# The first two quads on eight token tiles, with the transposes of the other eight between their products

### Which function is being tuned?

```python
def reference(x, Wq, bq, Wk, bk, Wv, bv, Wo, bo, SU_ug, SU_dp, Wscale_ug, Wscale_dp, W_up, W_gate, W_down):
    # x (8, 2048, 2048); W_up, W_gate (8192, 2048); W_down (2048, 8192)
    xn = layernorm(x)
    q, k, v = xn @ Wq.T + bq, xn @ Wk.T + bk, xn @ Wv.T + bv
    kv = cumsum((elu(k) + 1) * v, axis=1)
    s = ((elu(q) + 1) * kv * SCALE) @ Wo.T + bo
    u = fwht(xn * SU_ug) / 64
    up, gate = u @ W_up.T * (Wscale_ug[:8192] * 64), u @ W_gate.T * (Wscale_ug[8192:] * 64)
    y = fwht(silu(gate) * up * SU_dp) / 64
    y = y @ W_down.T * (Wscale_dp * 64)
    return x + s * silu(y)
```

### What does the change do?

The tiles of x get other places in SBUF, and each is loaded as two halves of 1024 columns; the raw weights of job 0 are loaded behind the eighth tile. TensorE transposes tiles 0 to 7, and then tiles 8 to 15 one at a time, each behind one of eight products of quads 0 and 1. The lists of ScalarE, VectorE and GpSimd are merged in the same manner: the copies, casts, sums, seeds and epilogues of the first two quads stand between the statistics, the scaling and the copies of tiles 8 to 15. GpSimd scales tiles 2, 5, 7, 10 and 13 (before: also 15), and builds `h128su` (16 instructions) behind the sums instead of ahead of the first tile. The diff, cut to its core:

```diff
@@ -257,9 +258,15 @@
...
-        xt += [xt[7], xt[8], xt[9], xt[11]]
+
+
+        split = lambda a: [a[:, 0:1024], a[:, 1024:2048]]
+        xset = [split(b5d[:, b, 1].rearrange("p k t -> p (k t)").bitcast(F32)) for b in range(7)]
+        xring = split(wring[1][:, 3072:7168].bitcast(F32))
+        xf16 = [f16[:, 1024:2048], f16[:, 3072:4096]]
+        xt = [xset[0], xset[6], xset[5], xset[1], split(stg[:]), split(f16[:, 0:2048]), split(f16[:, 2048:4096]), split(xroom[:]),
+              xset[2], xset[3], xset[4], xring, xf16, xring, xf16, xset[2]]
+        XROOM = {12: (5, 6), 13: (11,), 14: (12,), 15: (8,)}
...
@@ -400,10 +407,11 @@
         @blk.sync
         def _(e):
             def load_x(i):
-                if i >= 12:
-                    wait_xn(e, 11 if i == 15 else i - 5)
+                for a in XROOM.get(i, ()):
+                    wait_xn(e, a)
                 tt = XO[i]
-                e.dma_start(xt[i], x_d[tt * 128:(tt + 1) * 128, :]).then_inc(s_ldx[i].h, 16)
+                for o in range(2):
+                    e.dma_start(xt[i][o], x_d[tt * 128:(tt + 1) * 128, o * 1024:(o + 1) * 1024]).then_inc(s_ldx[i].h, 16)
...
@@ -533,14 +541,18 @@
                         wait_mm(e, n, p)
                         e.dma_start(b5d[:, place(n, o), h].rearrange("p k t -> p (k t)"), src).then_inc(s_bl[(b, h)].h, 16)
 
-            for i in range(16):
+            for i in range(8):
                 load_x(i)
-                if i == 9:
-                    load_raw(0, 0)
-                    load_raw(0, 1)
+            load_raw(0, 0)
+            load_raw(0, 1)
+            for i in range(8, 13):
+                load_x(i)
             store_xr(0)
             load_raw(1, 0)
+            load_x(13)
             load_raw(1, 1)
+            load_x(14)
+            load_x(15)
             store_xr(1)
...
@@ -628,13 +640,28 @@
                     e.wait_ge(s_s2m.h, 2 * i - 2)
                 e.dma_start(wbf[i % 2][:], wd_d[jd, r // 2][:, (r % 2) * 1024:(r % 2 + 1) * 1024]).then_inc(s_wb[i % 2].h, 16)
 
-            def sums0(m):
+            def sums0(m, b):
+
                 h = m // 4
                 o = (m % 4) * 128
                 c = lambda b: b5d[:, b, h, :, o:o + 128]
                 e.wait_ge(s_trE.h, 4 * (m + 1))
-                s_b2.inc(e.tensor_tensor(c(4), c(6), c(0), op=ALU.subtract))
-                s_b2.inc(e.tensor_tensor(c(2), c(0), c(1), op=ALU.add))
+                if h == 1:
+                    wait_xn(e, 10 if b == 4 else 15)
+                if b == 4:
+                    s_b2.inc(e.tensor_tensor(c(4), c(6), c(0), op=ALU.subtract))
+                else:
+                    s_b2.inc(e.tensor_tensor(c(2), c(0), c(1), op=ALU.add))
+
+            def normal(i):
+                e.wait_ge(s_ldx[i].h, 32)
+                e.wait_ge(s_nm.h, i + 1)
+                if i >= 2:
+                    e.wait_ge(s_trF.h, 2 * (i - 1))
+                for o in range(2):
+                    ins = e.tensor_scalar(xnnat[i % 2][:, o * 1024:(o + 1) * 1024], xt[i][o], lnv[i % 2][:, 2:3],
+                                          lnv[i % 2][:, 3:4], op0=ALU.mult, op1=ALU.add)
+                s_xp.inc(ins)
...
@@ -649,31 +676,42 @@
...
             constants()
-            for i in range(16):
-                if on_pool(i):
-                    e.wait_ge(s_ldx[i].h, 16)
-                    e.wait_ge(s_nm.h, i + 1)
-                    if i >= 2:
-                        e.wait_ge(s_trF.h, 2 * (i - 1))
-                    s_xp.inc(e.tensor_scalar(xnnat[i % 2][:], xt[i], lnv[i % 2][:, 2:3], lnv[i % 2][:, 3:4],
-                                             op0=ALU.mult, op1=ALU.add))
-                if i >= 4 and i % 2 == 0:
-                    sums0(i // 2 - 2)
-                if i == 11:
-                    wsum(0, 0, 0)
-                if i == 13:
-                    wsum(0, 1, 0)
+            normal(2)
+            sums0(0, 4)
+            sums0(0, 2)
+            normal(5)
+            sums0(1, 4)
+            sums0(1, 2)
+            normal(7)
+            wsum(0, 0, 0)
+            sums0(2, 4)
+            sums0(2, 2)
+            sums0(3, 4)
+            wsum(0, 1, 0)
+            sums0(3, 2)
+            normal(10)
             wsum(0, 0, 1)
             wsum(0, 1, 1)
-            sums0(6)
-            sums0(7)
-            for u, some in ((0, 0), (1, 0), (0, 1), (1, 1)):
-                wsum(1, u, some)
+            normal(13)
+            wait_xn(e, 13)
+            wsum(1, 0, 0)
+            wsum(1, 1, 0)
+            sums0(4, 4)
+            sums0(5, 4)
+            wsum(1, 0, 1)
+            wsum(1, 1, 1)
+            for b in (4, 2):
+                for m in range(4, 8):
+                    if b == 2 or m >= 6:
+                        sums0(m, b)
+            scaled()
             for n in range(NQ):
                 nxt = 2 * (n // 4 + 1)
                 i = n - S2_QUAD + 2
...
@@ -733,7 +771,8 @@
...
+            def transposes(i):
                 wait_xn(e, i)
                 for f in range(2):
                     if i >= 1:
@@ -742,6 +781,11 @@
                         ins = e.transpose(ps_t[f][:, k * 128:(k + 1) * 128],
                                           xnnat[i % 2][:, (8 * f + k) * 128:(8 * f + k + 1) * 128], identb)
                     s_trF.inc(ins)
+
+            for i in range(8):
+                transposes(i)
+
+            LATE = {(0, M4): 8, (0, M5): 9, (0, M1): 10, (0, M2): 11, (1, M3): 12, (1, M4): 13, (1, M7): 14, (1, M6): 15}
 
             def wait_operands(p, n):
 
@@ -756,7 +800,7 @@
                     if p == M3:
                         e.wait_ge(s_b0.h, 4 * (h + 1))
                     elif p == M4:
-                        e.wait_ge(s_b2.h, 8 * (h + 1) - 1)
+                        e.wait_ge(s_b2.h, 7 + 5 * h)
                     elif p == M1:
                         e.wait_ge(s_b2.h, 8 * (h + 1))
                     elif p == M7:
@@ -790,6 +834,8 @@
                                        skip_group_check=p not in (M3, M4))
                     s_mm.inc(ins)
                     side(n, [a for a, _b in ORDER].index(p))
+                    if (n, p) in LATE:
+                        transposes(LATE[(n, p)])
 
         @blk.scalar
...
@@ -963,32 +1010,62 @@
 
             e.dma_start(cols[:], cols_d).then_inc(s_con.h, 16)
             e.dma_start(mats[:], mats_d).then_inc(s_con.h, 16)
...
+            def copy_m3(n):
+                wait_mm(e, n, M3)
+                if n >= 2:
+                    e.wait_ge(s_w.h, n - 1)
+                s_m3.inc(e.copy(mw[n % 2], bank(n, 0)))
+
...
             root(0)
             for i in range(16):
                 if i + 1 < 16:
                     root(i + 1)
-                if not on_pool(i):
-                    e.wait_ge(s_ldx[i].h, 16)
-                    e.wait_ge(s_nm.h, i + 1)
-                    if i >= 2:
-                        e.wait_ge(s_trF.h, 2 * (i - 1))
-                    s_xn.inc(e.activation(xnnat[i % 2][:], xt[i], AF.Identity, bias=lnv[i % 2][:, 3:4],
-                                          scale=lnv[i % 2][:, 2:3]))
+                normal(i)
                 if i >= 1:
                     transposed(i - 1)
-                if i == 12:
+                if i == 6:
                     wcast(0, 0)
-                if i == 13:
+                elif i == 7:
                     wcast(0, 1)
+                elif i == 8:
+                    copy_m3(0)
+                elif i == 10:
+                    copy_v(0)
+                elif i == 12:
+                    wcast(1, 0)
+                    wcast(1, 1)
+                elif i == 13:
+                    copy_m3(1)
+                    epilogue(0, 12)
+                elif i == 14:
+                    epilogue(0, 21)
             transposed(15)
-            for n in range(NQ + 1):
+            epilogue(0, 11)
+            epilogue(0, 22)
+            copy_v(1)
+            for n in range(2, NQ + 1):
                 nxt = 2 * (n // 4 + 1)
                 epilogue(n - 1, 12)
                 if n < NQ:
-                    wait_mm(e, n, M3)
-                    if n >= 2:
-                        e.wait_ge(s_w.h, n - 1)
-                    s_m3.inc(e.copy(mw[n % 2], bank(n, 0)))
+                    copy_m3(n)
                 evacuate(n, 0)
                 evacuate(n, 1)
                 final(n - 1, 0)
@@ -1020,13 +1097,7 @@
                 if n % 4 == 0 and n >= 4:
                     wcast(nxt - 1, 1)
                 if n < NQ:
-                    wait_mm(e, n, M1)
-                    if n >= 2:
-                        e.wait_ge(s_c22.h, n - 1)
-                    s_vs.inc(e.copy(vs[n % 2], bank(n, 2)))
-                if n == 0:
-                    wcast(1, 0)
-                    wcast(1, 1)
+                    copy_v(n)
                 evacuate(n, 5)
                 evacuate(n, 6)
 
@@ -1143,9 +1214,9 @@
...
@@ -1165,6 +1236,8 @@
                 o = (m % 4) * 128
```

(110 more changed lines are left out.)

### What did one profiled run look like?

How to read it: one execution, slowest core, us unless ns; L and a number is a source line. 1 busy time by engine, 2 the same in 40 slices (tenths; PEclk the granted TensorE clock), 3 DMA queues, 4 the chain that set the end, 5 groups by cost and what they waited for, 6 DMA issues and landing times.

```text
span 3422.2 us, 51541 instructions; the slowest of 8 cores (3407.9 to 3422.2 us)
## 1 busy us (share of the span) xinstructions
PE 3299.8 (96%) x15298; PEld 1496.4 (44%) x15298; DVE 1489.3 (44%) x1944; ACT 1412.2 (41%) x2365; POOL 1756.1 (51%) x1300
## 2 busy tenths in 40 slices
PE   3999999989999999999999999999999999999888
PEld 3444444434444444444444444444444444444333
DVE  6776666572222222222222222224315163553867
ACT  6455555534444444444444444444433321111232
POOL 7765555655545545446445545555555444543522
PEclk9999999999999999999999999999999999999999
DMA  7446766555555555555554564557445346648798
GB/s 249 151 149 182 220 178 191 155 180 154 136 138 154 137 139 143 141 147 136 141 155 133 134 165 130 135 159 208 163 156 200 114 184 223 233 161 262 254 281 284
DMA packets 201259, 595.04 MB, mean 174 GB/s; under 512 B 20512, under 2 KB 106784, under 8 KB 151840
## 3 DMA queue, kind: packets, MB, share of 16 engines
q1 hardware_dynamic: 151616, 521.21, 45.9%
q0 software_dynamic: 18432, 33.56, 7.5%
q10 hardware_dynamic: 30944, 36.99, 4.5%
HBM read 455.36 MB, written 169.87 MB: 183 GB/s over the span
## 4 chain that ended last, share of the span: by engine, by line
PE 85%; DMA 6%; DVE 5%; issue 3%; POOL 1%; ACT 0%; DVEq 0%; ACTq 0%; SPq 0%; POOLq 0%
PE ps L788 80%; DMA xl<-xb 4%; PE ps_s L726 2%; PE ps_s L730 2%; DVE bset L1063 1%; DMA raw<-wj 1%; POOL wring L605 1%; DVE stats L1148 1%; DMA ctx<-ctxst 1%; DVE ps_s L1139 0%; DMA bset<-x 0%; DVE f L1110 0%; PE ps_s L723 0%; PE ps_s L722 0%; PE ps_s L719 0%
## 5 line engine op out<-in xcount | busy, mean ns | idle before, releaser
L788 PE MATMUL ps<-bset,wring 128*128 128x512 bf16 x14336 | 3220.1, 380 | 57.0 <-DVE ps L1223 29.1
L788 PEld LDWEIGHTS ps<-bset,wring 128*128 128x128 bf16 x14336 | 1402.0, 98 | 1770.8 <-issue 101.2
L605 POOL TENSOR_TENSOR wring<-raw 128x512 bf16<-128x512 f32 x960 | 1260.8, 1340 | 728.0 <-PE ps L788 613.1
L1223 DVE TENSOR_TENSOR ps<-stg,ps 128x512 f32<-128x512 f32 x256 | 177.6, 694 | 973.0 <-ACT stg L1026 969.4
L615 POOL TENSOR_TENSOR wring<-raw 128x1024 bf16<-128x1024 bf16 x160 | 364.4, 2306 | 446.7 <-PE ps L788 446.6
L1204 DVE TENSOR_TENSOR ps<-ps,stg 128x512 f32<-128x512 f32 x256 | 178.6, 698 | 511.8 <-PE ps L788 510.9
L1026 ACT COPY stg<-ps 128x512 f32<-128x512 f32 x256 | 149.7, 585 | 569.1 <-PE ps L788 565.6
L927 ACT CAST s2o<-ps_s 128x512 bf16<-128x512 f32 x256 | 149.8, 585 | 329.3 <-PE ps_s L730 329.3
L629 POOL DMA_DIRECT2D wbf<-wd x128 | 72.8, 569 | 409.5 <-PE ps_s L730 404.7
L991 ACT COPY stg<-ps 128x512 f32<-128x512 f32 x256 | 149.3, 583 | 285.3 <-PE ps L788 285.2
L936 ACT CAST wring<-raw 128x512 bf16<-128x512 f32 x384 | 217.7, 617 | 61.6 <-PE ps L788 42.1
(11 more groups left out here) (73 smaller groups left out, 1079.6 us busy)
## 6 DMA issues: line engine op xcount, KB each, us to landing
raw<-wj SPq DMA_DIRECT2D x192, 1024.0 KB, 6.9
wbf<-wd POOLq DMA_DIRECT2D x128, 256.0 KB, 5.4
y<-yst SPq DMA_DIRECT2D x256, 128.0 KB, 5.2
wr<-s2o SPq DMA_DIRECT2D x128, 256.0 KB, 3.8
bset<-y SPq DMA_DIRECT2D x32, 1024.0 KB, 9.1
raw<-wr SPq DMA_DIRECT2D x32, 1024.0 KB, 7.0
f<-acc SPq DMA_DIRECT2D x21, 1024.0 KB, 11.0
acc<-f SPq DMA_DIRECT2D x18, 1024.0 KB, 3.9
```

The lines of the kernel that those rows point to most:

```text
L605: s_ws.inc(e.tensor_tensor(wring[j % 2][:, w * 1024 + u * 512:w * 1024 + (u + 1) * 512], raw[u][:, a * 512:(a + 1) * 512], raw[u][:, b * 5 ...
L788: ins = e.matmul(bank(q, role), wring[job(q) % 2][:, w * 1024 + k * 128:w * 1024 + (k + 1) * 128], b5d[:, place(q, b), half_of(q), k, :], ...
L1223: s_c11.inc(e.tensor_tensor(bank(n, 2), vs[n % 2], bank(n, 0), op=ALU.subtract))
```

### How long did it take before?

| what | before |
|---|---|
| time, median of 3 runs | 3422.15 us |
| the profiled execution's own time | 3423.93 us |
| span of its slowest core | 3422.2 us |
| TensorE busy with matmuls | 3299.8 us (96%) |
| GpSimd busy | 1756.1 us (51%) |
| VectorE busy | 1489.3 us (44%) |
| ScalarE busy | 1412.2 us (41%) |
| mean granted TensorE clock, by core | 0.987 to 0.996 |
| DMA, mean | 174 GB/s |

### What did the forecast say?

The prediction took GpSimd to set the pace ahead of quad 2 and TensorE to be full behind it. Both chains gave 10 to 12 us, less a little for list waits: 10 us gained, 3412 us, range 3402 to 3424 us.

### What happened to the run time?

Change in run time: +0.89%.

The changed kernel takes 3452.15 us (median of 4 runs, 3449.32 to 3455.86), 1.0089 times the kernel before, 95% interval 1.0075 to 1.0102. Against the undisturbed runs of before (3420.88 and 3422.15 us; two others of 3987 and 4036 us are left out of the ratio) it is about 30 us slower. The range of the prediction, 3402 to 3424 us, does not hold it, and the direction is wrong.

A forecast was written before the change was run, and what follows sets the result against it.

The forecast's parts named there:

- The products move into TensorE's idle time: Ahead of quad 2: twelve products (12 x 1.73 = 21 us) move into TensorE's idle time between transposes; no product is removed.
- GpSimd sets the pace, its last block sum ends at 107 us: GpSimd behind tile 7, scaled at 45.5 us: 60 us of sums and scalings; M1 of quad 2 needs the last sum.
- The last transposes are at 94 us: Other chain, tiles 11, 13 and 14, whose loads wait for each other's scaling: last transposes estimated at 94 us.
- Three products ahead of quad 2, 6 us: TensorE after the last transposes at 94 us: three products remain, then quad 2 starts at 100 us.
- A little for the four lists waiting for one another: Four in-order engine lists: a little taken off the 10 to 12 us of both chains for mutual waits, leaving 10 us.
- The way to the other side, 3429 us by quad 2 at 117 us: Merged lists pass waits on, some 15 us for each of three late tiles: quad 2 at 117 us, kernel 3429 us.
- The difference made ahead of quad 2 lasts to the end: From quad 2 on TensorE is full, so the gain of 10 us should last to the end.
- The reading of the row that gives quad 2 before the change: TensorE's 24.33 us row before the change, read as quad 1's fifth product onwards: quad 2 starts at about 110.6 us.

### Why was the prediction wrong?

The main cause of the slower kernel is that the last tiles of x reach TensorE late: the loads of tiles 13 and 14 wait for rooms, and VectorE's list holds the late tiles behind steps that wait for products. Quad 2, which needs all 16 tiles, starts at 140.6 us instead of 110.6. Of the 30.0 us, 21.7 go when two things are undone together (quad 2 at 118.9 us; the kernel took 3432.32 us). Giving tiles 13 and 14 rooms that are free early brings 11.2 us (140.6 to 129.4; the kernel took 3444.35 us). Moving most of VectorE's steps of quad 0 behind the next tile's statistics brings 9.5 us alone (131.1; 3442.99 us) and 10.5 us with the free rooms (118.9).

- **"The products move into TensorE's idle time": right, and without value.** The first product started at 57.7 us instead of 84.4. But quad 2 hangs on the tiles, not on TensorE, and TensorE's idle time moved into the waits between the products (13.8 us for one of them).
- **"GpSimd sets the pace, its last block sum ends at 107 us": the first step that failed.** The work behind tile 7 was about right in amount (57 us against 60), but it ended at 144.4 us. GpSimd began it 5.7 us later than forecast, and then waited 28.6 us for the mean and root of tile 13, which VectorE finished only behind the statistics of tile 14. Its list was full before the change, when nothing held it up; in the merged list it was no longer what ends last.
- **"The last transposes are at 94 us": mis-sized by 36 us.** They ran at 129.9 us. The prediction named the mechanism, loads that wait for a scaling, but gave 94 us as an estimate without terms (and the room of tile 14 is that of tile 12, not of 13). Each link is load, statistics, a root that stands in ScalarE's list ahead of the scaling of the tile before, and that scaling, which gives the next room: 12.7 us from the issue of tile 13's load to that of tile 14. With the new rooms and the lists as before the change, the first product came at 101.7 us, 17.3 us later than before the change, and the kernel took 3439.1 us; with free rooms for these two tiles it came at 85.3 us, though that kernel too took 3439.63 us, since another wait stood in its way (a VectorE sum of 32.0 us, below).
- **Three products ahead of quad 2, 6 us: mis-sized by 5 us.** From the last transposes to quad 2 it took 10.8 us. The three products took 6.97 us, at a granted clock of 0.76, and then TensorE waited 2.07 us for VectorE's last two block sums, which took 4.10 us together (0.68 us each at the shortest) beside GpSimd's.
- **"A little for the four lists waiting for one another": mis-sized.** VectorE's seeds of quad 0 stood ahead of the statistics of tiles 10 and 12, its first epilogue ahead of those of tile 15, and they waited 6.95, 6.41 and 5.05 us for TensorE and ScalarE. Their price at quad 2 was 9.5 to 10.5 us, as much as the whole gain that was forecast.
- **The way to the other side, 3429 us by quad 2 at 117 us, named the mechanism** (a late tile's load, statistics, scaling and transposes one after another) but made it 7 us of loss instead of 30: the chain begins where tile 11 is scaled, and that was only at 84.2 us, since two of VectorE's waits lie ahead of it. With VectorE's steps moved, the load of tile 13 was issued at 74.1 us instead of 84.3.
- **"The difference made ahead of quad 2 lasts to the end": right**, with the other sign: 30.0 us at quad 2, 29.5 us at the last Hadamard product.
- **The reading of the row that gives quad 2 before the change** calls it the fifth product of quad 1 onwards. The row of 14 products begins with the third product of quad 1, and five of them lie ahead of quad 2; the 110.6 us are right.
- **The clock was not in the sum, and hardly belonged there.** The granted clock was 0.77 from 50 to 100 us and 0.75 from 100 to 150 us (1.00 before), and in the stretch from 90 to 100 us, with TensorE idle, it was 0.50, the level of 1.2 GHz; a product took up to 3.6 us instead of 1.7. The Trainium skill, page "TensorE: Matmul & The Clock Gate", section "Part 1: The HAM clock gate (the "warmup" mystery)", says that the clock is at 1.2 GHz when TensorE has been idle and at 2.4 GHz when it is busy; the trace agrees, with 0.50 there and 1.00 in the full stretches behind. With matmuls that nobody reads in the waits, the products took 2.7 us less in all and quad 2 started at 140.3 us; the kernel took 3450.17 us. The low clock follows from the waits; it is no more than a small part of the loss, though that run brought back too little of it to put a number on the part.

What stays open: with both undone, quad 2 is still 8.3 us later than before the change, and the gain that was forecast is not there. The trace of that kernel shows two candidates. VectorE took the statistics of tile 15 at 85.3 us, but finished its numbers only from 104.1 us on, behind two epilogues of quad 0; and TensorE's longest wait is 8.6 us, for the weight casts that stand behind two late tiles in ScalarE's list. That either is the reason was not tried.

### What carries over to other kernels?

Before work is put into an engine's idle time, ask what the next stage waits for: here it was the last tile, and each engine's list had to keep the tiles' steps ahead of anything that waits for a product. In an in-order list, a step whose data are there loses all that the step ahead of it waits, so the statistics of the next tile belong ahead of a seed that waits for TensorE. The last steps of a tile's numbers should stand ahead of such steps too, as the traces suggest (not tried). When buffers are given a new place, count how many tiles lie between a room's last reader and its next load: two tiles back made each load wait for a scaling, and the first product came 17 us later even with nothing merged.

### What did the runs show of the hardware?

In the kernel with unmerged lists and free rooms, a VectorE sum of two bf16 tiles in SBUF (128x1024), 0.68 us at its shortest, took 32.03 us while GpSimd ran 21 sums without a pause beside it. It ended 0.6 us after GpSimd had gone over to the scalings that build `h128su`, which read a 128x128 tile and a column. The same sum took 31.8 to 32.1 us on all eight cores. The Trainium skill, page "SBUF — State Buffer", section "SBUF: two separate sides", says that a VectorE operation with two SBUF inputs and a GpSimd operation that reads SBUF lock each other out for a whole instruction. The trace agrees that VectorE is held up, but for 21 of GpSimd's instructions in a row and not for one (the longest of these groups has a mean of 2.1 us each). It is not always so: in the changed kernel two such sums started amid five GpSimd sums without a pause (133.1 to 144.4 us) and took 1.57 and 2.60 us, each beside no more than two GpSimd sums. What made the difference stays open, so a row of GpSimd sums can hold a short VectorE sum for as long as it lasts, but need not.

ScalarE loaded its tables two times more in the changed kernel's start, since the first epilogues (exponential) now stand between roots. Its timeline:

```profile
110.34 1.28 ACT L864 ACT_TABLE_LOAD   x1
...
116.80 1.28 ACT L1001 ACT_TABLE_LOAD   x1 [4.54 <-DVE lnv L1229]
...
123.12 1.28 ACT L864 ACT_TABLE_LOAD   x1
```

Before, the switch came once, at 102.76 us.
